# A decay matrix from a scan, and the same matrix from exponentials of differences

### Which function is being tuned?

```python
x = silu(conv(x_B_C))                       # 4 taps along time
dt = softplus(dt + dt_bias); dA = exp(dt * -exp(A_log))
def step(state, inp):                       # over the 512 positions of a sequence
    dA_t, dtx_t, B_t, C_t = inp
    state = state * dA_t[..., None, None] + dtx_t[..., None] * B_t[:, :, None, :]
    return state, einsum('bhpn,bhn->bhp', state, C_t)
yn = rms_norm_per_group(y + x * D) * norm_weight * silu(gate)
out = yn @ out_proj_w.T
```

### What does the change do?

The step phase no longer stores the decays exp(a) but the running sums of a (from a product that was already there for other uses), turned, as a rounded high part and the rest. In each slot two products of 10 rows (high and low part of the sums at t, against ones, and minus the sums at s, against a block of ones per head) give the differences for four heads each; they use the bank `p_ye`. VectorE clips each half to at most 0 and adds -1e30 where s > t, and ScalarE takes Exp. The first product and clipping stand behind the middle projections (on VectorE ahead of the last middle convolution), the second behind `turn_in` on TensorE. Per slot the broadcast load of 512 KB becomes four small loads. On ScalarE the second batch of masks of a slot moves behind the slot's end projections' evacuations and Silu.

```diff
 # step phase
-            dve.memset(dat[:, :, 0:1], 0.0).then_inc(dtc, 1)
-            act.activation(e[:], a[:], ACT.Exp).then_inc(ac, 1)
+                act.activation(e[:, h * 512:(h + 1) * 512], pc[2 + h][:], ACT.Copy).then_inc(ac, 1)
...
+                act.activation(dat[:, 0, 4 * j:4 * j + 4, :].rearrange("h a t -> h (a t)"), pt[j % 2][0:HEADS, :], ACT.Copy).then_inc(hc, 1)
+                dve.tensor_tensor(low, pt[j % 2][0:HEADS, :], high.bitcast(F32), ALU.subtract).then_inc(dtc, 1)
 # scan phase, loads
-            def load_dab(hf, g, s):
-                sp.dma_start(dab[:, s % 2, :].rearrange("p (h t) -> p h t", h=HPG),
-                             dat_dram[bass.ds(g * HPG, HPG), bass.ds(hf * HT + s * P, P)].partition_broadcast(P))\
-                    .then_inc(dab_ld[s % 2], 16)
+            def load_sums(hf, g, s):
+                for b in range(2):
+                    src = dat_dram[b, bass.ds(g * HPG, HPG), bass.ds(hf * HT + s * P, P)]
+                    sp.dma_start(ct[b:b + 1, s % 2, :].bitcast(F32).rearrange("p (h t) -> p h t", h=HPG),
+                                 src.rearrange("(o h) t -> o h t", o=1)).then_inc(c_ld[s % 2], 16)
+                    sp.dma_start(cs[2 + b * HPG:2 + (b + 1) * HPG, s % 2, :].bitcast(F32), src).then_inc(c_ld[s % 2], 16)
 # VectorE
-            def scan(n, it, s, free):
-                dve.wait_ge(dab_ld[r], it * (16 * GU // 2) + 16 * (s // 2 + 1))
-                dve.wait_ge(b_done, free + 1)
-                dve.tensor_tensor_scan(out=dec[:, r, :], data0=dab[:, r, :], data1=eye8[:].rearrange("p h t -> p (h t)"),
-                                       initial=0.0, op0=ALU.mult, op1=ALU.add).then_inc(scan_done, 1)
+            def cut(u, s, half, free):
+                rows = dec[:, s % 2, half * 512:(half + 1) * 512].rearrange("p (h t) -> p h t", t=P)
+                dve.wait_ge(gap_done, 2 * u + half + 2)
+                dve.wait_ge(b_done, free + 1)
+                dve.scalar_tensor_tensor(out=rows, in0=p_ye[:].rearrange("p (h t) -> p h t", t=P), scalar=0.0,
+                                         in1=future[:].rearrange("p (o t) -> p o t", o=1).to_broadcast([P, HPG // 2, P]),
+                                         op0=ALU.min, op1=ALU.add).then_inc(cut_done, 1)
...
-                if not (kind == "last" and s >= SLOTS - 2):
-                    scan(u + 2, it + (s + 2) // SLOTS, (s + 2) % SLOTS, u + 1)
-                for what, j in mid:
-                    if what == "x":
-                        conv(q + 1, j, 1 - b)
+                conv_all(mid[:-1])
                 if has_next(s, kind):
-                    x_and_m(u + 1, it + (s + 1) // SLOTS, (s + 1) % SLOTS)
+                    cut(u + 1, s + 1, 0, u)
+                conv_all(mid[-1:])
+                if has_next(s, kind):
+                    x_parts(u + 1, it + (s + 1) // SLOTS, (s + 1) % SLOTS)
+                    cut(u + 1, s + 1, 1, u)
+                    masked(u + 1, s + 1)
 # ScalarE
+            def decay(u, s, half):
+                rows = dec[:, s % 2, half * 512:(half + 1) * 512]
+                act.wait_ge(cut_done, 2 * u + half + 2)
+                act.activation(rows, rows, ACT.Exp).then_inc(dec_done, 1)
...
                 if has_next(s, kind):
+                    decay(u + 1, s + 1, 0)
                     tokens(u + 1, (s + 1) % SLOTS, u)
+                    decay(u + 1, s + 1, 1)
...
+                extra(end)
                 q_masks(it, s, 1)
-                extra(end)
 # TensorE
+            def gaps(u, it, s, half, read):
+                r = s % 2
+                if half == 0:
+                    pe.wait_ge(c_ld[r], it * (64 * GU // 2) + 64 * (s // 2 + 1))
+                    pe.wait_ge(t1_done, read + 1)
+                else:
+                    pe.wait_ge(cut_done, 2 * u + 2)
+                pe.matmul(p_ye[:], cs[:, r, :], ct[:, r, half * 512:(half + 1) * 512], start=True, stop=True).then_inc(gap_done, 1)
...
                 extra(mid)
                 if has_next(s, kind):
+                    gaps(*n, 0, 3 * q + c)
                     turn_in(u + 1, hf * HQ + g * GQ + (s + 1) // 4, (s + 1) % SLOTS, u)
+                    gaps(*n, 1, 3 * q + c)
```

More of the change, by code:

```diff
@@ L276, in step_phase @@
         masks = sb("masks", [P, 4, P])
-        dat = sb("dat", [HEADS, NT, P])
+        dat = sb("dat", [HEADS, 2, NT, P], F32R)
         pc = [ctx.enter_context(nc.psum_tensor(f"st_pc{i}", [P, 512], F32)) for i in range(6)]
         pt = [ctx.enter_context(nc.psum_tensor(f"st_pt{i}", [P, 512], F32)) for i in range(2)]
-        ld, v, ac, mm, tr, dtc, out = (S("st_" + n) for n in ("ld", "v", "ac", "mm", "tr", "dtc", "out"))
+        ld, v, ac, mm, tr, hc, dtc, out = (S("st_" + n) for n in ("ld", "v", "ac", "mm", "tr", "hc", "dtc", "out"))
         block = ctx.enter_context(nc.Block())
@@ L292, in _ @@
             sp.dma_start(masks[:], S.masks_dram).then_inc(ld, 16)
-            sp.wait_ge(dtc, 5)
-            sp.dma_start(dat_dram, dat[:].rearrange("h a t -> h (a t)")).then_inc(out, 16)
+            sp.wait_ge(dtc, 4)
+            sp.dma_start(dat_dram.rearrange("b h t -> h b t"), dat[:].bitcast(F32).rearrange("h b a t -> h b (a t)")).then_inc(out, 16)
             sp.wait_ge(v, 13)
-            sp.wait_ge(ac, 10)
+            sp.wait_ge(ac, 11)
             sp.dma_start(par_dram.rearrange("g p a k h -> p g (a k h)"),
@@ L326, in _ @@
             dve.tensor_copy(par_of(DT_), by_head(dt)).then_inc(v, 1)
+            dve.wait_ge(ac, 7)
             for j in range(4):
-                dve.wait_ge(tr, j + 1)
-                dve.tensor_copy(dat[:, 4 * j:4 * j + 4, :].rearrange("h a t -> h (a t)"), pt[j % 2][0:HEADS, :]).then_inc(dtc, 1)
-            dve.wait_ge(dtc, 4)
-            dve.memset(dat[:, :, 0:1], 0.0).then_inc(dtc, 1)
-            dve.wait_ge(ac, 6)
+                dve.wait_ge(hc, j + 1)
+                high, low = (dat[:, b, 4 * j:4 * j + 4, :].rearrange("h a t -> h (a t)") for b in range(2))
+                dve.tensor_tensor(low, pt[j % 2][0:HEADS, :], high.bitcast(F32), ALU.subtract).then_inc(dtc, 1)
             dve.tensor_tensor(par_of(WDT_), by_head(t1), by_head(dt), ALU.mult).then_inc(v, 1)
@@ L343, in _ @@
             act.activation(an[:], al[:], ACT.Exp).then_inc(ac, 1)
-            act.wait_ge(v, 11)
-            act.activation(e[:], a[:], ACT.Exp).then_inc(ac, 1)
-            act.wait_ge(mm, 2)
+            act.wait_ge(mm, 4)
+            for h in range(2):
+                act.activation(e[:, h * 512:(h + 1) * 512], pc[2 + h][:], ACT.Copy).then_inc(ac, 1)
             for h in range(2):
@@ L353, in _ @@
                                    ACT.Exp).then_inc(ac, 1)
+            for j in range(4):
+                act.wait_ge(tr, j + 1)
+                act.activation(dat[:, 0, 4 * j:4 * j + 4, :].rearrange("h a t -> h (a t)"), pt[j % 2][0:HEADS, :], ACT.Copy).then_inc(hc, 1)
         @block.tensor
@@ L361, in _ @@
                     pe.matmul(pc[i + h][:], masks[:, m, :], a[:, h * 512:(h + 1) * 512], start=True, stop=True).then_inc(mm, 1)
-            pe.wait_ge(ac, 4)
+            pe.wait_ge(ac, 5)
             for j in range(4):
@@ L406, in ssm_phase @@
         sg = sb("sg", [P, 4, 512])
-        dab = sb("dab", [P, 2, HPG * P])
+        cs = sb("cs", [P, 2, P], F32R)
+        ct = sb("ct", [P, 2, HPG * P], F32R)
         dec = sb("dec", [P, 2, HPG * P])
-        eye8 = sb("eye8", [P, HPG, P])
+        ident = sb("ident", [P, P])[:]
+        future = sb("future", [P, P])
         xs, dtx, xw, xd = (sb(n, [P, 2, 512]) for n in ("xs", "dtx", "xw", "xd"))
@@ L424, in ssm_phase @@
         q_max, q_safe, q_inv = (sb(n, [P, QB]) for n in ("q_max", "q_safe", "q_inv"))
-        ident = eye8[:, 0, :]
         p_in = [ps("p_in0"), ps("p_in1")]
@@ L435, in ssm_phase @@
         par_ld = [sem(f"par_ld{i}") for i in range(2)]
-        dab_ld = [sem(f"dab_ld{i}") for i in range(2)]
+        c_ld = [sem(f"c_ld{i}") for i in range(2)]
+        sel_ld, sel_ok = sem("sel_ld"), sem("sel_ok")
         in_done, cev, ctap, silu_cv = sem("in_done"), sem("cev"), sem("ctap"), sem("silu_cv")
         a_done, xs_done, bt_done = sem("a_done"), sem("xs_done"), sem("bt_done")
-        dtx_done, scan_done, m_done = sem("dtx_done"), sem("scan_done"), sem("m_done")
+        dtx_done, gap_done, cut_done, dec_done, m_done = (sem(n) for n in ("dtx_done", "gap_done", "cut_done", "dec_done", "m_done"))
         xw_done, xd_done = sem("xw_done"), sem("xd_done")
@@ L567, in prologue @@
                 sp.dma_start(cp[:], cp_dram[0]).then_inc(cp_ld, 16)
-                sp.dma_start(eye8[:], S.eye8_dram).then_inc(eye_ld, 16)
+                sp.dma_start(ident, S.ident_dram).then_inc(eye_ld, 16)
+                sp.dma_start(future[:], S.sel_dram[:, (HPG + 1) * P:]).then_inc(sel_ld, 16)
+                sp.dma_start(dec[:, 0, :], S.sel_dram[:, 0:HPG * P]).then_inc(sel_ld, 16)
+                sp.dma_start(dec[:, 1, 0:P], S.sel_dram[:, HPG * P:(HPG + 1) * P]).then_inc(sel_ld, 16)
```

(79 more changed lines are left out.)

### What does the profiler show before the change?

One profiled execution on the slowest core, in us unless ns is written; L12 is line 12 of the kernel. 1 busy time (PEld: TensorE's weight loads), 2 busy tenths in 40 slices (PEclk: granted clock), 3 DMA queues, 4 the chain that ended last, 5 costly groups with the idle time before them and its releaser, 6 DMA issues. The chain is left out here.

```text
span 3066.9 us, 42288 instructions
## 1 busy us (share of the span) xinstructions
PE 2629.5 (86%) x12424; PEld 2071.0 (68%) x12424; DVE 1944.7 (63%) x2480; ACT 1365.3 (45%) x2402; POOL 1697.2 (55%) x1364
## 2 busy tenths in 40 slices
PE   5478989888888888989989888988859999755998
PEld 5356767667666666767767666776648888553776
DVE  5457877777777777777777777777723222275333
ACT  3245556555555555555655555555532111111211
POOL 1258778787787878778787787877630000020000
PEclk9889999999999999999999999999979999857999
DMA  4443432344443445434333343423223220244211
GB/s 171 125 92 63 88 61 76 69 63 74 74 75 66 68 103 118 81 61 77 69 62 74 73 77 62 70 73 68 55 76 107 84 69 31 68 155 122 78 57 49
DMA packets 280126, 243.93 MB, mean 80 GB/s; under 512 B 24800, under 2 KB 215776, under 8 KB 279856
## 3 DMA queue, kind: packets, MB, share of 16 engines
q1 hardware_dynamic: 280048, 242.93, 36.3%
HBM read 201.06 MB, written 41.81 MB: 79 GB/s over the span
## 5 line engine op out<-in xcount | busy, mean ns | idle before, releaser
L653 POOL TENSOR_TENSOR m_q_acc<-m_q_acc,m_q_mask 128x576 f32<-128x576 f32 x448 | 654.7, 1461 | 298.8 <-ACT m_q_mask L906 241.7
L60 PE MATMUL m_p_in<-m_xn,m_wx 128*128 128x512 f32 x2304 | 574.7, 400 | 61.8 <-DVE m_cv L709 38.6
L709 DVE SCALAR_TENSOR_TENSOR m_cv<-m_p_in,m_cp,m_cv 128x511 f32<-128x511 f32 (+2 forms) x576 | 427.4, 747 | 207.0 <-ACT m_cv L868 193.0
L60 PEld LDWEIGHTS m_p_in<-m_xn,m_wx 128*128 128x128 f32 x2304 | 431.8, 191 | 163.6 <-DVE m_cv L709 45.2
L60 PE MATMUL m_p_gate<-m_wg,m_xn 128*128 128x512 f32 x1536 | 396.0, 408 | 62.6 <-ACT m_sg L880 53.8
L901 ACT ACTIVATE m_q_mask<-m_q_w 128x576 f32<-128x576 f32 x448 | 287.0, 674 | 326.7 <-DVE m_q_w L765 193.4
L60 PE MATMUL m_p_ou<-m_ow,m_yt 128*128 128x512 f32 x1536 | 395.5, 407 | 25.0 <-DVE m_ow L779 14.9
L60 PEld LDWEIGHTS m_p_gate<-m_wg,m_xn 128*128 128x128 f32 x1536 | 291.4, 195 | 147.2 <-ACT m_sg L880 72.8
L60 PEld LDWEIGHTS m_p_ou<-m_ow,m_yt 128*128 128x128 f32 x1536 | 284.3, 192 | 87.8 <-DVE m_ow L779 15.6
L718 DVE TENSOR_TENSOR_SCAN m_dec<-m_dab,m_eye 128x1024 f32<-128x1024 f32 x128 | 329.2, 2572 | 2.6 <-DMA m_dab<-dat 1.8
L1052 PEld LDWEIGHTS m_p_yi<-m_dtx,m_dec 128*128 128x128 f32 x2048 | 245.9, 194 | 125.4 <-DVE m_dec L731 80.9
(11 more groups left out here) (187 smaller groups left out, 4434.3 us busy)
## 6 DMA issues: line engine op xcount, KB each, us to landing
m_dab<-dat SPq DMA_DIRECT2D x128, 512.0 KB, 14.8
m_raw<-in_wx_dram SPq DMA_DIRECT2D x90, 256.0 KB, 3.0
m_raw<-in_ow_dram SPq DMA_DIRECT2D x64, 256.5 KB, 7.5
xnt<-n_xh SPq DMA_DIRECT2D x32, 512.0 KB, 2.9
m_raw<-in_wg_dram SPq DMA_DIRECT2D x62, 256.0 KB, 3.5
m_q_w<-in_w_dram SPq DMA_DIRECT2D x32, 288.0 KB, 4.7
dq<-m_q_res SPq DMA_DIRECT2D x32, 288.0 KB, 3.7
m_xn<-xnt SPq DMA_DIRECT2D x16, 512.0 KB, 10.7
```

The lines of the kernel that those rows point to most:

```text
L60: last = pe.matmul(out, stat(a, k), mov(b, k), start=(n == 0), stop=(n == 3 * kt - 1))
L653: pool.tensor_tensor(q_acc[:], q_acc[:], q_mask[:, j % 2, :, :], ALU.subtract).then_inc(q_add, 1)
L709: dve.scalar_tensor_tensor(out=cv[:, b, j, d:SEQ], in0=p_in[j % 2][:, 0:SEQ - d], scalar=cp[:, j, 3 - d:4 - d], in1=cv[:, b, j, d:SEQ], op ...
```

### How fast was the old version?

| | |
|---|---|
| median of 3 runs | 3066.99 us (3066.1 to 3071.34) |
| profiled execution | 3069.01 us, span 3066.9 us |
| busy share, TensorE (matmul) / VectorE / ScalarE / GpSimd | 86% / 63% / 45% / 55% |
| DMA, whole span | 243.93 MB, mean 80 GB/s |
| loads of the scan's decays | 128 of 512 KB, median 14.8 us to landing |

### What was expected?

The prediction took TensorE as the bound in the scan loop. It summed 64 us of products plus 100 us of stall minus 115 us given back, about 50 us slower: 3,115 us, range 2,985 to 3,230.

### What happened to the run time?

Run time went up by 14.2%.

The changed kernel takes 3505.6 us (3504.26 to 3511.78, 4 runs) against 3069.16 us (3066.1 to 3076.3, 4 runs): ratio 1.1422, 95% interval 1.1397 to 1.1447, or 436 us more. The profiled execution has a span of 3502.9 us.

What follows compares the result with a forecast made beforehand.

Steps and rivals of the forecast that it cites:

- TensorE sets the pace; at most 1.6 us a slot can be won: Scan loop: TensorE is busy about 13.5 of a slot's 15.1 us, leaving at most about 200 us in all to win.
- 64 us for two products a slot: TensorE, each slot: two added products at 0.25 us each, 0.5 us a slot, 64 us in all.
- A stall of 2 us in slots 1, 2 and 5, about 100 us: TensorE's second product waits for the first clipping, queued behind a convolution: up to 3.5 us, taken as 2 us.
- Table switches, about 205 us more on ScalarE, partly inside the chain: ScalarE: ten switches between Silu and Exp in eight slots, 1.28 us a load, partly between the products and the mask.
- Earlier evacuation and Silu, a shorter VectorE queue and a free GpSimd give back 115 us: Scan loop: these, with no scan holding up GpSimd, return perhaps 115 of the 200 us idle.

### Why was the prediction wrong?

It said 3115 us, 50 us slower, in a range up to 3230 us; the direction held, the size was off by almost nine times.

**The main cause.** The scan made the decay matrix in one instruction, for the chunk after next, a whole slot before anyone read it. The change makes it for the next chunk, inside the stretch in which that chunk's inputs are prepared, in six steps (product, clipping and Exp, twice) that pass between TensorE, VectorE and ScalarE. Each step is short, but together they lengthen the chain that ends in the mask product and starts the next chunk's products, and TensorE's other work of a slot no longer covers it. This was shown by taking pieces of the chain away: with the first clipping ahead of the convolutions, no table switches and the masks in their old place the kernel took 3234 us, and without the two Exp passes as well 3123 us. That is 382 of the 436 us (88%), while TensorE did all its new products.

Busy time of each engine over the whole span, in the kernel before, the changed one, the one with these three edits, and the one without the two Exp passes as well:

```profile
PE 2629.5 (86%) x12424; PEld 2071.0 (68%) x12424; DVE 1944.7 (63%) x2480; ACT 1365.3 (45%) x2402; POOL 1697.2 (55%) x1364
```

```profile
PE 2860.1 (82%) x12680; PEld 2262.8 (65%) x12680; DVE 1765.0 (50%) x2611; ACT 1728.8 (49%) x2825; POOL 1427.5 (41%) x1364
```

```profile
PE 2782.4 (86%) x12680; PEld 2179.4 (67%) x12680; DVE 1765.5 (55%) x2611; ACT 1502.8 (47%) x2663; POOL 1437.9 (44%) x1364
```

```profile
PE 2739.9 (88%) x12680; PEld 2158.0 (69%) x12680; DVE 1791.2 (57%) x2611; ACT 1372.0 (44%) x2407; POOL 1449.4 (46%) x1364
```

Of the 436 us, TensorE (PE) stood idle for 205 us more and was busy for 231 us more. Of the latter 129 us are the new products, and 102 us are the same matmuls as before, which took longer at a mean granted clock of 0.887 for 0.950. So the loss is idle time for about half of it, and longer matmuls at a lower clock, which goes with the waits (last point below), for nearly a quarter.

The same point of the loop in the two kernels, ahead of the chunk products of slot 3. Timeline of the kernel before:

```profile
624.49 0.58 ACT L888 ACTIVATE m_xs<-m_p_turn 128x512 f32<-128x512 f32 x1
...
625.21 0.69 DVE L727 TENSOR_TENSOR m_dtx<-m_p_turn,m_par 128x512 f32<-128x512 f32 x1 [2.00 <-ACT m_xs L888]
625.81 1.21 DVE L731 TENSOR_TENSOR m_dec<-m_dec,m_p_bg 128x1024 f32<-128x1024 f32 x1
...
627.51 1.89 PE L1052 MATMUL m_p_yi<-m_dtx,m_dec 128*128 128x64 f32 x16
```

and of the changed kernel:

```profile
724.37 1.28 ACT L920 ACT_TABLE_LOAD   x1
...
725.67 0.63 ACT L920 ACTIVATE m_dec<-m_dec 128x512 f32<-128x512 f32 x1
726.21 0.58 ACT L912 ACTIVATE m_xs<-m_p_turn 128x512 f32<-128x512 f32 x1
...
726.91 0.69 DVE L738 TENSOR_TENSOR m_dtx<-m_p_turn,m_par 128x512 f32<-128x512 f32 x1 [5.95 <-ACT m_xs L912]
727.52 0.68 DVE L728 SCALAR_TENSOR_TENSOR m_dec<-m_p_ye,m_future 128x512 f32<-128x512 f32 x1
728.24 0.63 ACT L920 ACTIVATE m_dec<-m_dec 128x512 f32<-128x512 f32 x1 [1.29 <-DVE m_dec L728]
728.97 1.22 DVE L746 TENSOR_TENSOR m_dec<-m_dec,m_p_bg 128x1024 f32<-128x1024 f32 x1 [0.77 <-ACT m_dec L920]
730.25 2.51 PE L1098 MATMUL m_p_yi<-m_dtx,m_dec 128*128 128x64 f32 x16 [2.83 <-DVE m_dec L746]
```

Before the token copy (`xs`) there are now a table load and an Exp: 1.84 us from 724.37 to 726.21. Between `dtx` and the mask product there are a clipping, an Exp and two hand-overs: 728.97 - 726.91 = 2.06 us where it was 625.81 - 625.21 = 0.60 us. That is about 3.3 us more in series in this slot, and TensorE waits 2.83 us for it where it did not wait before.

Point by point:

- **"TensorE sets the pace; at most 1.6 us a slot can be won."** This step failed. A TensorE busy for 90% of the time was read as the one bound, in the changed kernel too, so the sum has no price for what ScalarE and VectorE do one after the other ahead of the chunk's products. That is what cost most: without table loads the changed kernel got 85 us shorter, and taking the two Exp passes off, beside the three edits named above, gave 111 us, with TensorE's work the same each time. The kernel before had little room for such additions. Copies of 1.95 us a slot put on its ScalarE lengthened a round of eight slots from 130.2 to 133.0 us where no code was loaded, so some 1.6 us a slot was free. (That run took 100 us more in all, but 68.9 us of it stand in six waits beside the loading of code.) The change put some 3.3 us in series in the slot shown. The reading of the slot was also off, but by little: it is 16.3 us and not 15.1, with 1.7 us of idle time.
- **"64 us for two products a slot."** They are busy for 128.7 us, 503 ns each, twice the size. What they cost in time is not shown. Cutting them to 64 of 512 columns, beside the three edits named above, brought nothing back (3255 us against 3234 us), but TensorE's busy time did not fall by it either (2786.9 us for 2782.4): its granted clock was lower, 0.915 for 0.926, and other matmuls took longer.
- **"A stall of 2 us in slots 1, 2 and 5, about 100 us."** The place was right and the size too small. The waits there were 6.4, 4.2 and 5.1 us in one round, 265 us in all, because ScalarE's masks also hold up the evacuation that the taps wait for. But it was not an independent cost: with the first clipping ahead of the convolutions 74 us came back, and with the second product in another bank 55 us, since the wait moved to the chunk's products (131 to 267 us in the second case).
- **"Table switches, about 205 us more on ScalarE, partly inside the chain."** The count was right (162 loads, 208 us), but no time for it stood in the sum. Without them the kernel took 85 us less. The Trainium skill's page "ScalarE: Activation LUTs", under "What ACT_TABLE_LOAD costs", gives some 1.28 us for a load and 2.66 us for a switch with its drain. The load agrees (1283 ns); in the trace Exp starts 1.30 us after the load does and Silu had just ended, 0.02 us before it, so no drain beside it is seen here.
- **"Earlier evacuation and Silu, a shorter VectorE queue and a free GpSimd give back 115 us."** The waits named did go: TensorE's idle time at the gates fell from 62.6 to 6.4 us and at the convolution inputs from 61.8 to 32.4 us, and VectorE's busy time by 180 us. But TensorE's idle time as a whole rose from 437 to 643 us, so what these waits lost came up elsewhere and nothing was given back. The move of the end masks even cost 62 us when it was made alone in the kernel before (ratio 1.021, 1.019 to 1.023); undone in the changed kernel it gave 14 us. How the 62 us come about was not isolated.
- **The clock was left out.** Where TensorE stood for 4.16 us at the second product, the next stretch ran at half clock and the projection took 5.17 us for 3.03 us. Over the whole span the projection's matmuls grew from 395.5 to 470.0 us. With the first clipping moved ahead they fell to 400.6 us, but other groups slowed. In all the same matmuls took 102 us longer, a term that the sum does not have. It goes with the waits, and no run took it away alone.

**What stays open.** The last 55 us (3123 against 3068 us) were not split by a run. In the trace TensorE is busy 110 us longer there than in the kernel before, the new products being 120 us, and idle 56 us less, so by this reading they stand in TensorE's own work and no longer in waits. A decay matrix from exponentials made a chunk earlier, as the scan was, was not tried.

### What carries over to other kernels?

Before replacing one long instruction by several short ones, look at when its result is needed: a 2.57 us scan that ran a slot ahead was cheaper than some 3 us of steps in series just before the reader, even though it kept its engine busy longer. With a busy share near 90% on one engine, still follow one round of the loop through all engines, or put an idle pass of known length on another engine: the part that is paid tells how much slack the chain has. Look first whether the added time is spread evenly over the rounds: here two thirds of it stood in six waits that had to do with the longer program and not with the chain. A wait that is removed and comes up again at the next instruction is a sign that its length is set elsewhere.

### What did the runs show of the hardware?

GpSimd did the same 1364 instructions in 1427.5 us that took 1697.2 us beside the scan. The same multiplication of tokens in the kernel before, and in the changed one:

```profile
L661 POOL TENSOR_TENSOR m_xw<-m_xs,m_par 128x512 f32<-128x512 f32 x128 | 170.9, 1335 | 50.1 <-ACT m_xs L888 50.1
```

```profile
L671 POOL TENSOR_TENSOR m_xw<-m_xs,m_par 128x512 f32<-128x512 f32 x128 | 133.8, 1045 | 259.2 <-ACT m_xs L912 259.2
```

In the kernel before an operation on a single column took 2.50 us where a scan ran beside it, and 0.55 us where none did. The Trainium skill's page "SBUF — State Buffer", under "SBUF: two separate sides", says that VectorE and GpSimd share a pair of ports as an exclusive lock, which VectorE also takes for an instruction with two inputs from SBUF, against a GpSimd operation that reads SBUF. The scan has two such inputs and the clipping one, so the rows agree. The 270 us of which GpSimd was freed show up as more waiting: in the changed kernel it stands 765.2 us for masks, where it stood 241.7 us before.
